# First attention with two heads side by side on the row halves of the array, and stacks of eight heads made through DRAM

## The edit

Queries and keys of eight heads ("octet") are turned together in fp32 (12 transposes), copied out by ScalarE, split in two fp32r parts (upper and rest), stored to DRAM, and loaded back as stacks of 48 rows: even heads on partitions 0 to 63, odd heads on 64 to 127. The maxima are copied to a small tile and go into two more rows by DMA. A of two heads is written into two neighbouring banks, with the causal mask added by matmuls, and one VectorE instruction takes the maxima of both. All engines walk through the same list of steps: step s has A piece s and B piece s - 12, and the output matmuls of a group of four heads come in four runs. The first octet's split is VectorE's and GpSimd's, later ones GpSimd's. The factor of the subtraction moves to the values, output copies to ScalarE. Loads of later weights are spread over the pairs, and the value weights' loads go to a later stage.

```diff
+        qs, ks = sb("qs", [P, 2 * OCT_PAIRS, T2]), sb("ks", [P, 4, TP])
+        fq, fk = sb("fq", [P, TP]), sb("fk", [2 * HD, TP])
+        uq, rq = [sb(f"q_{n}", [P, T2]) for n in PARTS]
+        uk, rk = [sb(f"k_{n}", [2 * HD, TP]) for n in PARTS]
...
+        e = sb("e", [P, E_PAIRS, 2, PT_COLS])
...
+        lt, coef = sb("lt", [P, 8]), sb("coef", [P, 2])
...
+        psO = k.ps(ctx, "psO", [P, 512], F32)
+        psT = k.ps(ctx, "psT", [P, 512], F32)
+        psTb = psT[:, :].bitcast(BF16)
+        dram = lambda n, s: nc.dram_tensor(n, s, F32, kind="Internal").ap()
+        q_turned, k_turned = dram("q_turned", [OCTETS, 2, P, T2]), dram("k_turned", [OCTETS, 2, 2 * HD, TP])
...
+        def store_q(eng, o):
+            for n, part in enumerate((uq, rq)):
+                eng.dma_start(q_turned[o, n, :, :], part[:, :]).then_inc(s_sq[o], 16)
...
+        def load_q(eng, o):
+            eng.wait_ge(s_sq[o], 32)
+            at = o % 2 * OCT_PAIRS
+            for half in range(2):
+                for n, term in enumerate((0, 1, 0)):
+                    src = q_turned[o, term, :, :].rearrange("(p r d) n -> r d p n", p=OCT_PAIRS, r=2)[half]
+                    row = 64 * half + HD * n
+                    eng.dma_start(qs[row:row + HD, at:at + OCT_PAIRS, :], src).then_inc(s_lq[o], 16)
...
+        def split_q(eng, o):
+            if o:
+                eng.wait_ge(s_sq[o - 1], 32)
+            upper_part(eng, uq[:, :], fq[:, 0:T2]).then_inc(s_uq, 1)
+            eng.wait_ge(s_uq, o + 1)
+            rest_part(eng, rq[:, :], fq[:, 0:T2], uq[:, :]).then_inc(s_rq, 1)
...
+                sp.wait_ge(s_rq, 1)
+                store_q(sp, 0)
+                load_q(sp, 0)
...
+                for p in range(PAIRS0):
+                    o = p // OCT_PAIRS + 1
+                    sp.wait_ge(s_mT, p + 1)
+                    for half in range(2):
+                        sp.dma_start(qs[64 * half + 3 * HD:64 * half + 3 * HD + 2, p % (2 * OCT_PAIRS), :], mT[2 * half:2 * half + 2, p % 2, :]).then_inc(s_m[p % 2], 16)
+                    if p % OCT_PAIRS == 0 and o < OCTETS:
+                        sp.wait_ge(s_rq, o + 1)
+                        store_q(sp, o)
+                        sp.wait_ge(s_rk, o + 1)
+                        store_k(sp, o)
+                    if p % OCT_PAIRS == 1 and o < OCTETS:
+                        if o >= 2:
+                            sp.wait_ge(s_B, 10 * OCT_PAIRS * (o - 1))
+                        load_q(sp, o)
+                        load_k(sp, o)
+                    if p >= 4:
+                        for load in loads[2 * (p - 4):2 * (p - 4) + 2]:
...
+                for p in range(PAIRS0):
+                    cut(p)
+                    o = p // OCT_PAIRS + 2
+                    if p % OCT_PAIRS == 2 and o < OCTETS:
+                        pool.wait_ge(s_out, 4 * (o + 1))
+                        split_q(pool, o)
+                        split_k(pool, o)
+                    if p % 2:
+                        g = p // 2
+                        if g >= 1:
+                            add_pairs(g - 1)
+                        if 2 <= g + 1 < GROUPS:
+                            values(g + 1)
...
-                def q_out(n, r):
-                    act.wait_ge(s_Q, n + 1)
-                    act.activation(qT[0:96, r, :], psQ[0:96, 0:TP], ACT.Copy).then_inc(s_qT, 1)
-
-                def m_out(n, r):
-                    act.wait_ge(s_M, n + 1)
-                    act.activation(qT[96:98, r, 0:T + 1], psMb[96:98, 0:T + 1], ACT.Copy).then_inc(s_mT, 1)
...
-                            act.activation(e[:, s, r, B_AT[u]:B_AT[u] + B_COLS[u]], psB[:, (r + u) % 2, 0:B_COLS[u]], ACT.Exp,
-                                           scale=HD ** -0.5).then_inc(s_exp, 1)
...
+                def octet_out(o, n):
+                    rows, _, c0, cs = turns(o)[n]
+                    at = first_bank[n] if o == 0 else psT
+                    act.wait_ge(s_turn, 4 * o + n + 1)
+                    if o:
+                        act.wait_ge(s_rq if rows == P else s_rk, o)
+                    act.activation((fq if rows == P else fk)[:, c0 * P:(c0 + cs) * P], at[0:rows, 0:cs * P], ACT.Copy).then_inc(s_out, 1)
+
+                def m_out(p):
+                    act.wait_ge(s_M, p + 1)
+                    if p >= 2:
+                        act.wait_ge(s_m[p % 2], 32 * (p // 2))
+                    act.activation(one_pass(mT[:, p % 2, :]), psTb[0:4, 0:T2], ACT.Copy).then_inc(s_mT, 1)
+
+                def exps(t):
+                    p, u = divmod(t, BU)
+                    if p >= E_PAIRS:
+
+                        g, odd = divmod(p - E_PAIRS, 2)
+                        act.wait_ge(s_pv, 4 * g + (4 if odd else min(u + 1, 4)))
+                    for h in range(2):
+                        act.wait_ge(s_B, 2 * t + h + 1)
+                        act.activation(e[:, p % E_PAIRS, h, B_AT[u]:B_AT[u] + B_COLS[u]], psB[:, h, 0:B_COLS[u]], ACT.Exp,
+                                       scale=HD ** -0.5).then_inc(s_exp, 1)
+
+                def o_copy(g, half):
+                    c0, c1 = ((0, 512), (512, T2))[half]
+                    act.wait_ge(s_pv, 4 * g + 2 * half + 2)
+                    if g:
+                        act.wait_ge(s_oturn, 2 * (g - 1) + half + 1)
+                    act.activation(oT[:, c0:c1], psO[:, 0:c1 - c0], ACT.Copy).then_inc(s_oT, 1)
...
+                for s in range(STEPS):
+                    g, off = group_step(s)
+                    if octet_turn(s):
+                        octet_out(*octet_turn(s))
+                    if off == O_COPY[0] and g >= 0:
+                        o_copy(g, 0)
+                    if off == O_COPY[1] and g >= 0:
+                        o_copy(g, 1)
+                    if m_turn(s) is not None:
+                        m_out(m_turn(s))
+                    if 0 <= s - LAG < BU * PAIRS0:
+                        exps(s - LAG)
...
-                    if n == 0:
-                        dve.wait_ge(front.s_mask, 2)
-                    for u, tile in enumerate(A_TILES):
-                        dve.wait_ge(s_A, AU * n + u + 1)
-                        for i, k0, cols, at in tile:
-                            rows, bank = Q_ROWS[i], (AU * n + u) % 3
-                            scores, far = psA[0:rows, bank, at:at + cols], mpart[0:rows, s, i % 2:i % 2 + 1]
...
-                                last = dve.tensor_reduce(far, scores, AX.X, ALU.max, negate=True)
-                            else:
...
-                                    dve.wait_ge(s_max, AU * n + FAR_UNIT[i] + 1)
-                                last = dve.tensor_tensor_reduce(masked[0:rows, M_AT[i]:M_AT[i] + cols], scores, mask[0:rows, end - cols:end], -1.0, far if k0 else 3e38,
-                                                                ALU.add, ALU.min, negm[0:rows, s, i:i + 1])
...
+                def maxima(s):
+
+                    p, u = divmod(s, AU)
+                    dve.wait_ge(s_A, s + 1)
+                    for i, k0, cols, at, part in A_TILES[u]:
+                        rows = Q_ROWS[i]
+                        last = dve.tensor_reduce(mpart[0:rows, p % 2, i, :, part:part + 1], psA[0:rows, 2 * (s % 2):2 * (s % 2) + 2, at:at + cols], AX.X, ALU.max)
+                    last.then_inc(s_max, 1)
+
+                def negate(p):
+
+                    dve.wait_ge(s_max, AU * (p + 1))
+                    dve.tensor_reduce(negm[:, p % 2, :, :], mpart[:, p % 2, :, :, :], AX.X, ALU.max, negate=True).then_inc(s_neg, 1)
...
+                def o_out(g, half):
+
...
+                    dve.wait_ge(s_oturn, 2 * g + half + 1)
+                    dve.reciprocal(rc[:, c0:c1, :], o[:, :, :, HD]).then_inc(s_rc, 1)
+                    dve.wait_ge(s_rc, 2 * g + half + 1)
+                    if g >= 2:
+                        dve.wait_ge(s_att, 2 * (g - 1))
+                    dve.tensor_tensor(w[:, g % 2, c0:c1, :, :], o[:, :, :, 0:HD],
+                                      rc[:, c0:c1, :].unsqueeze(3).to_broadcast([P, c1 - c0, QH, HD]), ALU.mult).then_inc(s_on, 1)
...
+                for s in range(STEPS):
+                    g, off = group_step(s)
+                    for half in range(2):
+                        if off == O_OUT[half] and g >= 0:
+                            o_out(g, half)
...
+                    if s < AU * PAIRS0:
+                        maxima(s)
+                    q, u = divmod(s - AU, AU)
+                    if 0 <= q < PAIRS0:
+                        if u == 0:
+                            negate(q)
+                        if u == 1:
+                            m_high(q)
+                            m_low(q)
...
-                def turn_q(r, s):
-                    for c in range(NT):
-                        last = pe.transpose(psQ[0:96, c * P:(c + 1) * P], stack[:, s, c, r, 0:96], k.ident[:, :])
-                    last.then_inc(s_Q, 1)
...
```

(112 more changed lines are left out.)

467 lines of the change are left out of this document (175 added, 292 removed).

## The computation

```python
q = qkv[..., :2 * Hx].reshape(Bx, 2 * NQ, Sx, HD)
k = qkv[..., 2 * Hx:2 * Hx + G].reshape(Bx, NKV, Sx, HD)
v = qkv[..., 2 * Hx + G:].reshape(Bx, NKV, Sx, HD)
k = jnp.repeat(k, 2 * NQ // NKV, axis=1)
v = jnp.repeat(v, NQ // NKV, axis=1)
scores = jnp.einsum('bhqd,bhkd->bhqk', q, k) / math.sqrt(HD)
scores = jnp.where(causal, scores, -jnp.inf)
aw = jax.nn.softmax(scores, axis=-1)
lam = jnp.exp(jnp.sum(lambda_q1 * lambda_k1)) - jnp.exp(jnp.sum(lambda_q2 * lambda_k2)) + LAMBDA_INIT
aw = aw.reshape(Bx, NQ, 2, Sx, Sx)
aw = aw[:, :, 0] - lam * aw[:, :, 1]
attn = jnp.einsum('bhqk,bhkd->bhqd', aw, v) * (1.0 - LAMBDA_INIT)
```

## Where the time went without the edit

| what | value |
|---|---|
| time, median of 3 runs | 541.97 us (536.4 to 543.49) |
| profiled execution: time, span of its slowest core | 536.21 us, 534.5 us |
| TensorE matmuls busy | 414.7 us (78%) |
| VectorE busy | 348.9 us (65%) |
| ScalarE busy | 296.9 us (56%) |
| GpSimd busy | 175.2 us (33%) |
| store of a tile's projections to DRAM, issue to landing | 2.1 us (median of 6) |
| load of one head's queries from DRAM, 48 KB, issue to landing | 3.2 us (median of 32) |

### Profiler output for the unedited kernel

One profiled execution on the slowest core, in us unless ns is written; L12 is line 12 of the kernel. 1 busy time (PEld: TensorE's weight loads), 2 busy tenths in 40 slices (PEclk: granted clock), 3 DMA queues, 4 the chain that ended last, 5 costly groups with the idle time before them and its releaser, 6 DMA issues. The chain is left out here.

```text
span 534.5 us, 9544 instructions; the slowest of 8 cores (520.9 to 534.5 us)
## 1 busy us (share of the span) xinstructions
PE 414.7 (78%) x3493; PEld 265.8 (50%) x3493; DVE 348.9 (65%) x1051; ACT 296.9 (56%) x574; POOL 175.2 (33%) x287
## 2 busy tenths in 40 slices
PE   0781397979899999998677676799999999986234
PEld 0381164544454454453345235677777777653013
DVE  4563377797988988886325777764556556552694
ACT  2254284598887887887113577153644445641464
POOL 5000019637537537312330052033443234201020
PEclk9955599599999999999977678898999999899556
DMA  7961036668900000000021000000000000000100
GB/s 180 295 187 43 12 82 146 65 59 199 204 2 2 2 1 2 2 2 1 1 72 37 1 1 0 1 1 1 2 1 1 1 2 1 1 1 1 49 1 29
DMA packets 66406, 22.64 MB, mean 42 GB/s; under 512 B 53994, under 2 KB 63872, under 8 KB 66360
## 3 DMA queue, kind: packets, MB, share of 16 engines
q1 hardware_dynamic: 65088, 20.55, 17.2%
q10 hardware_dynamic: 1272, 1.48, 1.2%
HBM read 17.76 MB, written 3.48 MB: 40 GB/s over the span
## 5 line engine op out<-in xcount | busy, mean ns | idle before, releaser
L979 ACT ACTIVATE heads_e<-heads_psB 128x512 f32<-128x512 f32 (+3 forms) x160 | 85.8, 559 | 24.7 <-PE heads_psB L1150 23.0
L1941 ACT ACTIVATE attn_e<-attn_psS,attn_negm 128x709 f32<-128x709 f32 (+5 forms) x96 | 55.1, 582 | 69.4 <-DVE attn_negm L1985 69.4
L1985 DVE TENSOR_REDUCE attn_negm<-attn_psS 128x1 f32<-128x709 f32 (+5 forms) x96 | 48.7, 555 | 36.0 <-PE attn_psS L2078 36.0
L1150 PE MATMUL heads_psB<-heads_qT,heads_kT 98*128 98x197 bf16 (+2 forms) x320 | 56.9, 268 | 8.0 <-ACT heads_e L979 7.9
L1031 DVE CUSTOM_DVE_ANT_0 heads_masked<-heads_psA,raw_mask 128x454 bf16<-128x454 f32 (+3 forms) x128 | 50.7, 423 | 13.9 <-PE heads_psA L1139 13.7
L1139 PE MATMUL heads_psA<-heads_kT,heads_qT 96*128 96x454 bf16 (+6 forms) x256 | 56.6, 305 | 1.5 <-ACT heads_qT L955 1.0
L1167 PE MATMUL heads_psO<-heads_e,heads_v 128*32 128x197 f32 (+5 forms) x640 | 50.1, 371 | 1.4 <-POOL heads_e L935 1.4
L1026 DVE TENSOR_REDUCE heads_mpart<-heads_psA 128x1 f32<-128x512 f32 x64 | 41.4, 651 | 2.9 <-PE heads_psA L1139 2.8
L935 POOL TENSOR_SCALAR_AFFINE_SELECT heads_e<-heads_e 128x512 f32<-128x512 f32 (+1 forms) x48 | 27.3, 607 | 40.0 <-ACT heads_e L979 40.0
L1150 PEld LDWEIGHTS heads_psB<-heads_qT,heads_kT 98*128 98x128 bf16 x320 | 26.7, 99 | 26.9 <-ACT heads_qT L959 10.5
L1139 PEld LDWEIGHTS heads_psA<-heads_kT,heads_qT 96*128 96x128 bf16 (+1 forms) x256 | 20.0, 103 | 29.7 <-DVE heads_mpart L1026 14.1
(11 more groups left out here) (360 smaller groups left out, 975.6 us busy)
## 6 DMA issues: line engine op xcount, KB each, us to landing
front_w<-in_L_ffn_w SPq DMA_DIRECT2D x2, 1024.0 KB, 14.9
q_scratch<-qkv_o SPq DMA_DIRECT2D x6, 256.0 KB, 2.1
raw_raw<-q_scratch SPq DMA_DIRECT2D x32, 48.0 KB, 3.2
front_w<-in_L_ffn_w_gate SPq DMA_DIRECT2D x1, 1024.0 KB, 12.8
front_w<-in_L_ffn_w_up SPq DMA_DIRECT2D x1, 1024.0 KB, 15.9
front_w<-in_L_ffn_w_down SPq DMA_DIRECT2D x1, 1024.0 KB, 16.4
all_wc<-in_L_attn_Wc SPq DMA_DIRECT2D x1, 1024.0 KB, 9.8
all_wq<-in_L_attn_Wq SPq DMA_DIRECT2D x2, 512.0 KB, 11.8
```

The costliest lines, as they stand in the source:

```text
L979: act.activation(e[:, s, r, B_AT[u]:B_AT[u] + B_COLS[u]], psB[:, (r + u) % 2, 0:B_COLS[u]], ACT.Exp, scale=HD ** -0.5).then_inc(s_exp, 1)
L1150: last = pe.matmul(psB[:, (r + u) % 2, at:at + cols], kT[:, s, j * P:(j + 1) * P], qT[:, r, q0:q0 + cols], start=True, stop=True)
L1941: act.activation(e[0:rows, s, hh, K_AT[j]:K_AT[j] + w], psS[0:rows, b0:b0 + w], ACT.Exp, bias=negm[0:rows, s, u:u + 1], accum_out=sums[0:r ...
L1985: dve.tensor_reduce(negm[0:rows, s, u:u + 1], psS[0:rows, b0:b0 + w], AX.X, ALU.max, negate=True).then_inc(s_max, 1)
```

## Forecast, written ahead of the run

The prediction took no engine alone as the limit. 22 us gained in the loop and about 2 in the tail, against 20 lost at the start and 4 to late stacks, summed to about zero: 541 us, between 521 and 560.

## Timing with the edit

Run time went up by 13.0%.

| what | before | after |
|---|---|---|
| time, median of 6 runs each, side by side on one chip | 534.95 us (532.8 to 543.49) | 604.34 us (600.49 to 613.89) |
| ratio, 95% interval | | 1.1296 [1.1253, 1.1339] |
| profiled execution: span of its slowest core | 534.5 us | 598.8 us |
| mean granted TensorE clock, by core | 0.871 to 0.895 | 0.780 to 0.795 |
| first exponential, mean of the 8 cores | 99.6 us | 136.5 us |

The kernel became 13% slower, about 69 us. From the page after: the span, the busy time of each engine, and two lines of the page's 40 slices (15 us each; busy tenths of TensorE, and its granted clock in tenths).

What follows compares the result with a forecast made beforehand.

Steps and rivals of the forecast that it cites:

- VectorE's row maxima, 6.0 us a pair of heads: In the head loop, one VectorE instruction takes the maxima of two heads: estimated 6.0 us a pair.
- ScalarE, about 3.3 us a head: In the head loop, ScalarE loses query copies, shares maxima copies and gains output copies: from 3.9 to about 3.3 us a head.
- 4.1 us a head, 131 us for the loop: Loop of 32 heads, with ScalarE sometimes waiting: 4.1 us a head, 131 us instead of 154, 22 us gained.
- VectorE's 3.6: In the head loop, VectorE's maxima with the rest of its work: 3.4 to 3.6 us a head.
- First exponential near 123 us: Before the loop, the first stack's DRAM trip and twelve steps of first scores: near 123 us instead of 103, 20 lost.
- Late stacks, 4 us: In the loop, later stacks may arrive late, 1 to 2 us for each of three: 4 us lost.
- The tail 2 us shorter: From the last exponential to the next stage: shrinks by about 2 us.
- The slow side that was named: In the loop, output runs and late stacks hold ScalarE to 4.6 us a head: 558 us; slower by over 2%, chance 0.27.

Runs made afterwards that it cites:

- a run with three edits together: Changed kernel with B scores one head after the other, two added matmuls in steps without output matmuls, and later octets' raw loads behind the first stacks' loads: 617.27 us.

## Review

### Why the prediction was wrong: TensorE had no term in the sum

The prediction was 541 us, no change in sum; the kernel took 604.34 us, 1.13 times the time before. Main cause: TensorE. The change shortens the work of VectorE and ScalarE, but leaves TensorE with a chain of ordered work that is about as long as before: in the middle two heads take 9.6 us at full clock, the mean that they had. Its clock then stands at 0.50 from 95 to 170 us, and at 0.74 in the mean of the loop (first to last exponential), where it had been 0.99. So the loop took 182.9 us instead of 153.6 in the mean of the cores, and not the 131 that were predicted. The other half of the loss is a longer front, 35 us on the profiled core, where the first stack makes a trip through DRAM and the first scores wait in TensorE's order.

- **VectorE's row maxima, 6.0 us a pair of heads**, from 1.05 ns a column and 0.14 us an instruction: right. Their means were 1.22 us for 1024 columns and 1.10 for 908; all of them took 93.2 us for 16 pairs, 5.8 a pair. VectorE went from 35.67 to 22.81 us busy of 40 in the middle of the stage.
- **ScalarE, about 3.3 us a head**: right in size. In a pair at full clock it was busy 5.94 us, 3.0 a head.
- **4.1 us a head, 131 us for the loop**: the failed step, and the largest. The prediction named TensorE's new mask matmuls and the second scores (B, for the exponentials) that hardly overlap, and then gave TensorE no time; the 4.1 us are VectorE's 3.6 with a margin for waits of ScalarE. The loop took 182.7 us on the profiled core, 5.7 us a head. What sets it is seen in a pair that got full clock from end to end (269.80 to 279.40 us): 9.60 us, TensorE busy 8.54 of them. Part of TensorE's timeline for that pair:

```profile
269.32 0.47 PE L1186 MATMUL heads_psT<-all_ident,heads_mS 70*4 70x70 bf16 x6 [1.05 <-DVE heads_mS L1129]
...
271.24 0.85 PE L1233 MATMUL heads_psB<-heads_qs,heads_ks 50*128 50x384 f32 x4
272.02 1.22 PE L1253 MATMUL heads_psO<-heads_e,heads_v 128*32 128x198 f32 x24
273.16 0.36 PE L1212 MATMUL heads_psA<-heads_ks,heads_qs 48*128 48x198 f32 x2
...
273.93 0.45 PE L1233 MATMUL heads_psB<-heads_qs,heads_ks 50*128 50x256 f32 x4
274.31 1.00 PE L1253 MATMUL heads_psO<-heads_e,heads_v 128*32 128x198 f32 x24
...
278.90 0.47 PE L1186 MATMUL heads_psT<-all_ident,heads_mS 70*4 70x70 bf16 x6 [0.94 <-DVE heads_w L1140]
```

  First scores (A, for the maxima), masks, B and output matmuls follow each other with no gap until the turn of the maxima (L1186), which waits 0.94 us because its bank is shared with VectorE's output work. Two heads in 9.6 us are 4.8 us a head, what the kernel before needed. The halved first scores did not become halved TensorE time: at full clock A is busy 2.87 us of this pair, where two heads took 3.4 before (13.42 for eight, 163.79 to 203.91 us), and the masks take 1.55 that were not there.
- **The clock was not in the prediction.** Before, TensorE kept 1.00 from about 106 us to the end of the loop. After, three windows of 1 us show a fall (busy PE, clock, DMA share, GB/s):

```profile
206.00:207.00 1.00, 0.23 (x6) 1.00 0.71 114
207.00:208.00 1.00, 0.80 (x10) 1.00 0.00 0
208.00:209.00 1.00, 0.98 (x15) 0.52 0.00 0
```

  TensorE waits at the turn of the maxima, and then goes on at half rate until about 218 us, in a run of output matmuls. But not every such wait is followed by a fall: behind the one of 1.05 us at 268 us (first line above) the whole pair ran at 1.00. What the clock costs is shown by cores of one execution that run the same pair at both levels. With two matmuls added to the steps that have no output work, 114 matmuls took 10.33 us at 1.00 on one core and 13.56 at 0.66 on another. In a run with three edits together, 77 matmuls took 8.78 us at 1.00 and 12.38 at 0.54. With the two matmuls a step added and constant stacks in place of loaded ones, the whole loop took 161.1 us on a core at 0.98 and 180.3 on one at 0.83. The Trainium skill, page "TensorE: Matmul & The Clock Gate", section "HAM oscillation — how this bites in real kernels", describes that waits (for DMA in its example) between bursts of matmuls let the clock fall, so that the next burst begins at half rate. The trace agrees in part: the fall at 208 us came right behind a wait of 0.97 us, here for VectorE, but the wait of 1.05 us at 268 us was not followed by one. Nor does it bear out by itself how long the clock stays at 0.50 afterwards: from 160 to 170 us TensorE is busy 10.00 of 10 us and still at 0.50.
- **How much is chain, how much is clock**: an estimate. The loop of 161.1 us at a clock of 0.98 had no stack to wait for and 7 us or more of added matmuls in it (0.5 us a pair in 14 pairs, from the fourth and twelfth pairs at 1.00 with and without them), so the chain alone needs 154 us at most at full clock, about what the loop took before. With constant stacks, nothing added and the clock as it came, the loop took 177.9 us, and with all loads 182.9. Of the 52 us above 131, then, about 23 are the chain that the prediction left out, 24 the clock, and 5 late stacks. No run had real data and full clock all the way, so the split isn't shown.
- **First exponential near 123 us**: too low by 15; it came at 138.13, 35.2 us later than before instead of 20. The trip was sized from loads of 48 KB that take 3.2 us, with more for larger ones; the stacks of the first eight heads are 1641 KB (6 × 177.5 + 6 × 96), which took 17 us (95.4 to 112.6 us), with the DMA engines at 108 GB/s and a share of 1.02. Then came twelve steps of first scores, 25.5 us from first A to first exponential where it had been 9.0. The clock was 0.50 in both, so it isn't what made this longer: TensorE was busy 17.6 us instead of 8.8, and waited 7.9 instead of 0.2, longest (3.8 us) for the load of the maxima's rows. With the stack loads left out and constants in their place the kernel took 582.8 us, 21 less, and the first exponential came at 126.1 us in the mean instead of 136.5. Moving the raw loads of later heads behind the stacks gained nothing (609.8 us): the wait went from the maxima's row load to the raw rows.
- **Late stacks, 4 us**: right in size, by the same run without stack loads, whose loop is 5.0 us shorter in the mean (177.9 instead of 182.9), and 7.1 shorter than in the run that has only the raw loads moved as it has (185.0).
- **The tail 2 us shorter**: 11.0 instead of 11.7 us, of no weight.
- **The slow side that was named**, ScalarE held to 4.6 us a head by output runs, had the right engine waiting: ScalarE waits 55.2 us for B scores, 23.0 before. Its size was too small, since it too went without the clock. The order of the two heads' B matmuls isn't the cause of this wait: with one head's pieces first it was 55.0 us.

What stays open: why the clock stays at 0.50 from 112 to 170 us, and why a wait of about 1 us is followed by a fall at one place and not at another. TensorE has gaps in the first stretch (5.40 busy of 10 us from 150 to 160), but also full stretches, and added matmuls that kept it over 9 of 10 us busy didn't lift the clock there, while the thirteenth pair ran at 1.00 with them. Open, too, is what a first stack without the trip would need, since the run with constants had a wait of its own (7.8 us) in its place.

### What to carry to other kernels

When a change takes work from three engines, write out the ordered chain of the fullest one (here TensorE, 37.4 us busy of 40 before) with its own durations before counting a gain: the engines that were relieved, VectorE and ScalarE, only waited more. An engine that was nearly full at full clock can have a second price: here a wait of 0.97 us at 206 us was followed by 9 us at half clock (others of that length were not). A trip of a stage's first operands through DRAM stands in front of everything; size it by its bytes at the rate that loads of that shape got (here 113 GB/s a core), not by a small load's latency.

### What the runs showed of the hardware

- The granted clock can stay at 0.50 for a long time beside a busy TensorE: from 208 to 217 us of the changed kernel TensorE was busy 8.98 of 9 us at 0.50, and with matmuls added 9.08 to 9.78 of each 10 us from 122 to 172 us at 0.50. Two of its rises (170 to 171 us, 218 to 219 us) came in a run of 24 output matmuls (169.11 to 171.27 and 216.49 to 218.85 us).
- Cores of one execution, with one program, get different clocks for the same pair, 1.00 and 0.66, so that single pairs differ by a third between cores. Over a whole loop of 1664 matmuls, 161.1 us at 0.98 stood beside 180.3 at 0.83.
- Added work can make a stretch shorter: with two more matmuls in the steps without output matmuls the thirteenth pair took 10.1 to 10.3 us at 1.00 on all eight cores, without them 12.0 to 13.2 at 0.61 to 0.72.
- Loading 1.68 MB of stack rows, 16 partitions to a load, with all eight cores doing the same and next to nothing else in the queues, took 14.8 us on the slowest core, 113 GB/s at a DMA share of 0.84.
- Two matmuls on the row halves, 512 columns each, were followed by the next after 0.34 us at clock 1.00 (269.72 to 270.06 us).
